# Token tiles turned to features by DMA transposes in a two-layer transformer kernel on eight cores

## What was changed

The four kinds of turn no longer use TensorE, PSUM or VectorE: SyncE issues one transposing DMA for each tile, from the normalised tile in SBUF to its place in `kst`, `fm` or `fq`. Semaphores that count these transfers (`tp`, `tt`, `tq`, one for each of the four tiles of a block) stand in place of the waits on the transposes and copies. The order list is unchanged; the turns no longer take a turn of the three F banks, which are dealt out again to the other users. SyncE waits for the normalised tile, and for the last reader of the old contents of the destination, at the turn's place in its own order.

```diff
@@ -144,7 +144,7 @@
     return seq
 
 
-USES_BANK = ("pt", "ot", "t1", "g", "u", "t2", "q", "k", "v", "s", "o", "t3", "z")
+USES_BANK = ("ot", "g", "u", "q", "k", "v", "s", "o", "z")
 NORMS = ("pa", "a1", "a2", "ap", "a3")
 
 
@@ -263,11 +263,6 @@
                 chunk += 1
             while todo and at >= place[todo[0].before.last]:
                 self.seq.append(("wl", 0, todo.pop(0).which))
-
-    def t_use(self, k):
-
-        return self.use["t" + "12"[k // 4 % 2], k // 8, k % 4].number
-
 
 class Prog:
 
@@ -357,6 +352,10 @@
         self.kvt = [sem(f"kvt{i}") for i in range(2)]
         self.qb = sem("qb")
 
+        self.tp = [sem(f"tp{i}") for i in range(4)]
+        self.tt = [sem(f"tt{i}") for i in range(4)]
+        self.tq = [sem(f"tq{i}") for i in range(4)]
+
 
         self.sd, self.pl, self.zs, self.xd, self.ch, self.pb = map(sem, "sd pl zs xd ch pb".split())
 
@@ -432,9 +431,29 @@
             e.dma_start(out=G.kvd[:, b, :, 512 + i * 128:640 + i * 128].rearrange("c p d -> p c d"),
                         in_=G.vst[i % 2][:].rearrange("p (c d) -> p c d", c=8)
                         ).then_inc(G.kvt[i % 2], 16)
+        elif kind == "pt":
+            e.wait_ge(G.vb, 4 * b + i + 1)
+            wait(e, G.kvs, 16 * b)
+            e.dma_start_transpose(out=G.kst[:, :, i * 128:(i + 1) * 128], in_=G.vst[i % 2][:]
+                                  ).then_inc(G.tp[i], 16)
+        elif kind in ("t1", "t2"):
+            k = 8 * b + 4 * (kind == "t2") + i
+            e.wait_ge(G.xb, k + 1)
+            if kind == "t2":
+                wait_filled(e, G, ("u", b, NH - 1))
+            elif b:
+                wait_filled(e, G, ("v", b - 1, 7))
+            e.dma_start_transpose(out=G.fm[:, :, i * 128:(i + 1) * 128], in_=G.xnt[k % 2][:]
+                                  ).then_inc(G.tt[i], 16)
+        elif kind == "t3":
+            e.wait_ge(G.qb, 4 * b + i + 1)
+            if b:
+                wait_filled(e, G, ("z", b - 1, 7))
+            e.dma_start_transpose(out=G.fq[:, :, i * 128:(i + 1) * 128], in_=G.xq[i % 2][:]
+                                  ).then_inc(G.tq[i], 16)
         elif kind == "ks":
             for n in range(4):
-                wait_freed(e, G, ("pt", b, n))
+                e.wait_ge(G.tp[n], 16 * (b + 1))
             e.dma_start(out=G.kvd[:, b, :, 0:512].rearrange("c p k -> p c k"),
                         in_=G.kst[:]).then_inc(G.kvs, 16)
         elif kind == "cl":
@@ -606,12 +625,6 @@
                           tile_position=(0, 64 * h))
         mm.then_inc(G.av, 1)
 
-    def turn_bf16(src, u):
-        for c in range(8):
-            mm = t.transpose(G.Fb[u.bank][:, c * 128:(c + 1) * 128], src[:, c * 128:(c + 1) * 128],
-                             G.idb[:])
-        mm.then_inc(G.pf, 1)
-
     def turn_f32(src, u):
         for i in range(4):
             mm = t.transpose(G.F[u.bank][:, i * 128:(i + 1) * 128], src[:, i * 128:(i + 1) * 128],
@@ -684,34 +697,21 @@
         if kind not in USES_BANK:
             continue
         u, loads = P.use[item], loads_of(*item)
-        if kind == "pt":
-            t.wait_ge(G.vb, 4 * b + i + 1)
-            wait_free(t, G, u)
-            turn_bf16(G.vst[i % 2], u)
-        elif kind in ("t1", "t2"):
-            k = 8 * b + 4 * (kind == "t2") + i
-            t.wait_ge(G.xb, k + 1)
-            wait_free(t, G, u)
-            turn_bf16(G.xnt[k % 2], u)
-        elif kind == "t3":
-            t.wait_ge(G.qb, 4 * b + i + 1)
-            wait_free(t, G, u)
-            turn_bf16(G.xq[i % 2], u)
-        elif kind == "ot":
+        if kind == "ot":
             t.wait_ge(G.oe, 8 * b + i + 1)
             wait_free(t, G, u)
             turn_f32(G.of[i % 2], u)
         elif kind in ("g", "u"):
             if kind == "g" and i == 0:
                 for n in range(4):
-                    wait_freed(t, G, ("t1", b, n))
+                    t.wait_ge(G.tt[n], 16 * (2 * b + 1))
             wait_weights(t, G, loads[0])
             wait_free(t, G, u)
             features(loads[0], 1024 * (kind == "u"), u)
         elif kind in ("q", "k"):
             if kind == "q" and i == 0:
                 for n in range(4):
-                    wait_freed(t, G, ("t2", b, n))
+                    t.wait_ge(G.tt[n], 16 * (2 * b + 2))
             wait_weights(t, G, loads[0])
             wait_free(t, G, u)
             features(loads[0], 1024 * (i % 2), u)
@@ -729,7 +729,7 @@
             wait_free(t, G, u)
             band_sums(b, i // 2, i % 2, u)
         elif kind == "z":
-            wait_freed(t, G, ("t3", b, i % 4))
+            t.wait_ge(G.tq[i % 4], 16 * (b + 1))
             wait_free(t, G, u)
             token_rows(G.fq, i % 4, loads, u)
 
@@ -782,14 +782,14 @@
                         op1=ALU.max).then_inc(G.ch, 1)
         v.wait_ge(G.ch, 6 * n + 6)
         if n > 1:
-            wait_filled(v, G, ("t3", (n - 2) // 4, (n - 2) % 4))
+            v.wait_ge(G.tq[(n - 2) % 4], 16 * ((n - 2) // 4 + 1))
         v.tensor_scalar(out=G.xq[n % 2][:], in0=zi, scalar1=127.0, scalar2=None,
                         op0=ALU.min).then_inc(G.qb, 1)
 
     def wait_filled_tile(k):
 
         if k > 1:
-            v.wait_ge(G.pf, P.t_use(k - 2) + 1)
+            v.wait_ge(G.tt[(k - 2) % 4], 16 * ((k - 2) // 4 + 1))
 
     def unpack(n):
         half, g = divmod(n, 2)
@@ -826,7 +826,7 @@
             n = 4 * b + i
             wait(v, G.kvt[n % 2], 16 * (n // 2))
             if n > 1:
-                wait_filled(v, G, ("pt", (n - 2) // 4, (n - 2) % 4))
+                v.wait_ge(G.tp[(n - 2) % 4], 16 * ((n - 2) // 4 + 1))
             normalise(("pa", b, i), G.vst[i % 2][:], x[:, i, :], G.vb)
         elif kind == "tu":
             if i == 0:
@@ -900,15 +900,7 @@
         u = P.use[item]
         F, Fb, freed = G.F[u.bank], G.Fb[u.bank], G.fr[u.bank]
         v.wait_ge(G.pf, u.number + 1)
-        if kind == "pt":
-            wait(v, G.kvs, 16 * b)
-            v.tensor_copy(out=G.kst[:, :, i * 128:(i + 1) * 128],
-                          in_=Fb[:, 0:1024].rearrange("p (c k) -> p c k", c=8)).then_inc(freed, 1)
-        elif kind in ("t1", "t2", "t3"):
-            fm = G.fq if kind == "t3" else G.fm
-            v.tensor_copy(out=fm[:, :, i * 128:(i + 1) * 128],
-                          in_=Fb[:, 0:1024].rearrange("p (c k) -> p c k", c=8)).then_inc(freed, 1)
-        elif kind == "ot":
+        if kind == "ot":
             part = x[:, :, i * 128:(i + 1) * 128]
             v.tensor_tensor(out=part, in0=part, in1=F[:].rearrange("p (i d) -> p i d", i=4),
                             op=ALU.add).then_inc(freed, 1)
```

## The program it belongs to

```python
# layer 0: attention without projections (16 heads of 64; queries, keys, values = x * sign(vector)),
#          sigmoid in place of softmax, causal
x = x + attn0(layernorm(x))
# layer 0: gated feed-forward, 1024 -> 3072 -> 1024, weights int32 / 127
x = x + (silu(n @ wg.T) * (n @ wu.T)) @ wd.T          # n = layernorm(x)
# layer 1: banded attention, 256 tokens wide, no softmax, then a layer norm with weights
q, k, v = split(layernorm(x) @ W_qkv + b_qkv)
x = x + layer_norm(((q @ k.T / 512) * band) @ v, ln_w, ln_b)
# layer 1: ternary weights, each token's row quantised to integers in -128..127
n = layernorm(x); s = 127 / max(abs(n), axis=-1)
x = x + (clip(round(n * s), -128, 127) / s) @ w.T + bias
```

## The kernel as it stood

| what | value |
|---|---|
| median of 3 runs | 2834.68 us (2833.56 to 2838.33) |
| the profiled execution's own time | 2842.13 us |
| its span on the slowest core (2) | 2840.6 us |
| spans of the 8 cores | 2815.9 to 2840.6 us |
| mean granted TensorE clock, core 2 | 0.928 of full speed |
| TensorE matmuls busy | 2375.6 us, 84% |
| VectorE busy | 1244.1 us, 44% |
| ScalarE busy | 1274.1 us, 45% |
| share of the chain of waits: TensorE, VectorE, DMA | 67%, 13%, 9% |
| DMA: HBM traffic over the span | 158 GB/s |
| DMA: SyncE's queue, share of 16 engines | 44.9% |

### Profiler output for the unedited kernel

The page is one execution under the profiler, slowest core; times in us unless marked ns, Lnnn a source line. Parts: engine busy times, 40 slices in busy tenths (PEclk is TensorE's granted clock), DMA queues, the critical chain, the costliest instruction groups (busy, mean ns, idle before and its releaser), DMA issues.

```text
span 2840.6 us, 44974 instructions; the slowest of 8 cores (2815.9 to 2840.6 us)
## 1 busy us (share of the span) xinstructions
PE 2375.6 (84%) x12868; PEld 939.0 (33%) x13098; DVE 1244.1 (44%) x2294; ACT 1274.1 (45%) x1564; POOL 289.7 (10%) x278
## 2 busy tenths in 40 slices
PE   2576576898889987998989988999998999968973
PEld 1232232343333333333333333333333333333431
DVE  3532235644374436534274334643336423165335
ACT  1132032333444454454665666656666576721020
POOL 0100121101010101001010010100101001010012
PEclk9688897999999998999999999999999999989996
DMA  8399884366335842466334753357533445313720
GB/s 200 60 225 217 217 192 119 102 221 191 123 99 174 243 141 72 140 216 186 127 97 164 223 173 95 112 164 226 152 113 104 132 162 189 108 49 109 255 100 30
DMA packets 175318, 427.66 MB, mean 151 GB/s; under 512 B 49008, under 2 KB 57200, under 8 KB 174960
## 3 DMA queue, kind: packets, MB, share of 16 engines
q1 hardware_dynamic: 168176, 399.59, 44.9%
q0 software_dynamic: 6912, 25.17, 6.0%
HBM read 389.04 MB, written 60.82 MB: 158 GB/s over the span
## 4 chain that ended last, share of the span: by engine, by line
PE 67%; DVE 13%; DMA 9%; issue 7%; ACT 2%; DVEq 1%; POOL 0%; SPq 0%; ACTq 0%; POOLq 0%
PE F L627 27%; PE F L651 10%; PE O L604 9%; PE S L588 8%; PE F L636 8%; DMA wb<-w 4%; DVE st L746 2%; ACT at L528 2%; DVE st L747 2%; PE F L611 1%; PE F L661 1%; PE F L617 1%; DMA kvd<-kst 1%; DVE of L860 1%; DVE xnt L757 1%
## 5 line engine op out<-in xcount | busy, mean ns | idle before, releaser
L528 ACT ACTIVATE at<-S 128x1024 bf16<-128x1024 f32 (+3 forms) x1152 | 1032.8, 951 | 915.7 <-PE S L588 913.6
L627 PE MATMUL F<-fm,w 128*128 128x512 bf16 x3954 | 959.6, 390 | 67.9 <-DVE fm L909 15.6
L627 PEld LDWEIGHTS F<-fm,w 128*128 128x128 bf16 x4096 | 384.7, 100 | 602.2 <-issue 212.2
L588 PE MATMUL S<-qh,kv 64*128 64x512 bf16 (+3 forms) x2304 | 350.7, 377 | 76.2 <-DVE qh L847 46.3
L651 PE MATMUL F<-w,h 128*128 128x512 bf16 x1485 | 360.0, 388 | 51.6 <-DMA w<-wd 28.7
L604 PE MATMUL O<-at,kv 128*64 128x512 bf16 (+3 forms) x2304 | 353.9, 388 | 58.1 <-DVE of L860 53.0
L484 POOL TENSOR_TENSOR rs<-ve,half 128x1 f32<-128x1 f32 x160 | 112.5, 703 | 2050.7 <-DVE ve L751 2050.7
L548 ACT ACTIVATE sg<-F 128x512 f32<-128x512 f32 x192 | 114.6, 597 | 335.3 <-PE F L627 327.5
L917 DVE SCALAR_TENSOR_TENSOR sg<-F,sg 128x512 f32<-128x512 f32 x192 | 132.5, 690 | 298.8 <-ACT sg L548 298.6
L651 PEld LDWEIGHTS F<-w,h 128*128 128x128 bf16 x1536 | 142.0, 99 | 253.1 <-issue 110.2
L854 DVE TENSOR_TENSOR at<-at,tri 128x256 bf16<-128x256 bf16 x256 | 79.0, 326 | 278.0 <-ACT at L528 274.9
(11 more groups left out here) (65 smaller groups left out, 1420.7 us busy)
## 6 DMA issues: line engine op xcount, KB each, us to landing
w<-wb SPq DMA_DIRECT2D x464, 512.0 KB, 4.3
kv<-kvd SPq DMA_DIRECT2D x288, 256.0 KB, 3.7
wb<-w SPq DMA_DIRECT2D x48, 512.0 KB, 12.3
x<-XIN SPq DMA_DIRECT2D x32, 512.0 KB, 5.3
XOUT<-x SPq DMA_DIRECT2D x32, 512.0 KB, 4.8
w<-wgu POOLq DMA_DIRECT2D x24, 512.0 KB, 11.5
kvd<-vst SPq DMA_DIRECT2D x32, 256.0 KB, 6.0
kvd<-kst SPq DMA_DIRECT2D x8, 1024.0 KB, 7.0
```

Of the source, the lines that this page charges most:

```text
L528: a.activation(out=G.at[g % 4][:, :, 0:n], in_=G.S[g % 2][:, :, 0:n], func=AF.Sigmoid, scale=0.5).then_inc(G.sa, 1)
L588: mm = t.matmul(G.S[g % 2][:, h, 0:512 - q0], keys[r, p % 4 * 128:p % 4 * 128 + 128], Q[r, q0:512], start=True, stop=True)
L627: mm = t.matmul(G.F[u.bank][:], weights(load)[:, w0 + dc * 128:w0 + dc * 128 + 128], G.fm[:, dc, :], start=dc == 0, stop=dc == 7)
```

## A guess before measuring

The prediction took TensorE to bound the kernel, busy for 84% of the span and carrying 67% of the chain of waits. It summed 2835 - 102 + 64 + 15 = 2812 us, with a range of 2745 to 2905 us.

## Measured

New time over old: 1.0202, so slower.

The changed kernel takes 2887.44 us (median of 4 runs, 2878.74 to 2918.71), the kernel before 2835.45 us beside it. The ratio is 1.0202, with a 95% interval of 1.0126 to 1.0279: slower by about 52 us. In some executions the cores of one die, or of both, show a lower clock than in the others and the time is clearly longer; ratios leave these out, so that experiments are told as ratios and not as medians, and rows are read from cores without it.

A forecast was written before the change was run, and what follows sets the result against it.

The forecast's parts named there:

- -102: Whole kernel: removing 1024 TensorE transposes saves about 102 us of TensorE's work, nearly all of it on the path.
- +64: Ahead of each block's first gate and query products: two 6 us landing rounds replace about 8 us, 4 us more at 16 places.
- About 15 us at the start and the end: Two more landing rounds ahead of the first keys and one ahead of the last products, about 15 us added.
- SyncE's weight and key loads stand behind its new waits, I count nothing for them: SyncE's queue: loads stand behind new waits, but rings hold five weight tiles and eight key chunks, so nothing was added.
- The rival told: Transposes land after 9 us beside weight loads: 160 us at 16 places, 25 at the ends, 2918 us; chance of slower 0.42.
- a term only at the end: Ahead of the last products, which already wait 18.8 us for `fq`: one more landing round, within the 15 us.

## Afterwards

### Why the prediction was wrong

The prediction was 2812 us, faster than before, in a range of 2745 to 2905. The kernel took 2887 us: in the range, but slower by 2.0% (1.3 to 2.8%). That it lies in the range is luck: two terms of the sum, -102 and +64, hardly came, and the largest loss had no term.

The main cause of the measured outcome: the transposes are transfers, and in the first 13% of the kernel, while weights fill the DMA engines, VectorE waits for them to land before it can reuse its two buffers. At the start this cost 10.4 us on cores 0 to 3, mostly two rounds of landing one behind the other. Ahead of block 0's queries it cost 20 us more: one transpose landed after 27.3 us and the next after 22.6 us, and TensorE was idle for 25.3 us. So these cores were 32.6 us behind by block 0's queries, of 35.8 us at the end. With only the 20 turns of the start and of the time in which weights are converted given back to TensorE, and 108 still by DMA, the ratio to the kernel before fell from 1.020 to 1.005; how much of that is the full engines and how much the wait for a landing as such was not separated. Moved to DMA alone, the turns ahead of the gate and query products (`t1`, `t2`) cost 0.6%, those of the quantised tiles (`t3`) 0.8% and those to the keys (`pt`) 0.75%, together about as much as all of them (2.0%). The Trainium skill, "DMA: Bandwidth & Descriptors", section Rules for kernel authors, says that transfers issued by different engines all run on the same 16 DMA engines; the trace agrees, since SyncE's transposes and GpSimd's weights were both late there, at a DMA share of 1.08 to 1.19.

Point by point:

- "About 102 us of TensorE's work goes, nearly all of it on the path" is the step that failed. The transposes did go, but they lay largely in time in which TensorE would have waited anyway, or the wait for the landing took their place. With `t1` and `t2` alone moved to DMA, 51 us less of work, the kernel was 16.0 us behind at block 0's queries and 16.7 us at the end, so the places in between won nothing. With 512 transposes of a constant tile added to the changed kernel, at the places of `t1` and `t2`, its ratio to before stayed where it was (1.0194 against 1.0202), and the mean span of the cores rose by about 5 us; at the places of `pt` and `t3` it was 1.0187 and 4 us. TensorE's 84% busy and its two thirds of the chain are averages over the kernel. At the two places of a block where all four tiles must be turned, the wait that ends last is VectorE's chain of statistics and normalisation: behind block 0, 12 to 14 us for four tiles ahead of the gate products and 20 to 30 us ahead of the query products. The page before showed it, as 90.6 us of idle time ahead of the transposes that read `xnt`: work behind a wait on another engine comes free when it is removed only if that wait gets shorter. The prediction named this wait, and still took the transposes behind it off the sum.
- "Two landings of 6 us at each of 16 places, 64 us": wrong too, and in the kernel's favour. In the middle of the kernel a transpose mostly lands after 3 to 7 us, and VectorE's normalisations are 3 to 5 us apart anyway. From the first normalised tile to block 4's first gate product it took 18.1 us before and 16.6 us after. So the +64 and half of the -102 belong to places where next to nothing changes.
- "About 15 us at the start and the end": the start was right in its mechanism, two more rounds of landing ahead of the first keys, and near in size, 10.4 us at the first attention (that the first transpose took 17.7 us to land cost only 3.0 us of it, since the plain stores beside it were as late before). The end did not lose a round: the last part won 10 us, of which about 9 us is the shorter wait for the quantised tiles there (35.9 us before, 27.1 us after, on core 2).
- "SyncE's weight and key loads stand behind its new waits, I count nothing for them": the rings held, as said (on core 2 TensorE waited 42.3 us for the weights `wd` and `wb` before and 37.7 us after), but the contention that mattered was that of turns with weights in the DMA engines. The 20 us lost between block 0's gate and query products (12.8 to 32.6 us behind) had no term in the sum. The rival told (a transpose lands after 9 us "beside the weight loads") had the mechanism, but spread over 16 places with 160 us, where landings of 17 to 27 us came at the start and at one place only.
- The turns of the quantised tiles had a term only at the end. They have little other work between a turn and the product that needs it. With these alone by DMA, TensorE waited 63.6 us for them where it had waited 39.7 us, and cores 0 to 3 lost 22.6 us up to block 7, of which 10.9 us came back at the end.
- Where the work removed did count: the turns to the keys stand between products that wait for nothing. With these alone by DMA the kernel won 15 us from block 1 to block 6, after it had lost 28.7 us in the start and the time in which weights are converted.

The size of the -102 was off as well. The other 512 transposes, taken at the price of those that read `xnt`, are cheaper in the trace of the kernel before:

```profile
L611 PE MATMUL F<-idb,vst 128*128 128x128 bf16 x256 | 21.6, 233 | 36.8 <-DVE vst L757 35.7 <-DVE fm L909 0.6 <-DVE x L913 0.5
L611 PE MATMUL F<-idb,xq 128*128 128x128 bf16 x256 | 21.5, 232 | 0.0
```

That makes 94 us on core 2, and such rows also count the time in which a transpose overlaps the product beside it: with no other product in flight the 1024 took 73 us on cores 0 to 3. TensorE's busy time on these cores fell from 2394 to 2336 us, by 59 us and not by 102 (means of the traces, in which some records are missing), and adding 512 back raised it by 30 us (`t1`, `t2`) and 27 us (`pt`, `t3`). Its idle time rose by 94 us: the difference is the 35.8 us. The mean granted clock of these cores fell from 0.935 to 0.921: it went to half (0.50, 1.2 GHz) while TensorE stood idle ahead of block 0's queries. How much the clock alone cost was not isolated.

### What to carry to other kernels

Before moving work to the DMA engines, look at their share of busy time at the place of each transfer, not at its mean: here 45% in the mean (SyncE's queue) hid two places with the engines full, and they made most of the result. Before counting removed work as a gain, look at what the engine waits for just ahead of it: transposes behind a 90 us wait on VectorE are no gain until VectorE's chain gets shorter. A mixed form, with the turns on TensorE at the start and while weights are converted, comes near the time of before (ratio 1.005) but not below it, and giving the quantised tiles' turns more distance to their products would be the next thing to try; it was not tried here.

### What was unexpected of the hardware

- SyncE is held for 1.23 us by the issue of a transposing transfer of 256 KB, where a plain one of the same size takes 0.36 us; and with the DMA engines full that issue took 14.3 and 18.4 us, in which SyncE issues nothing else.
- The 128 transposes made 135,159 DMA packets more (310,477 against 175,318), 1056 for each 256 KB, and took the share of SyncE's queue from 44.9% to 51.6%.
- A transposing transfer of 256 KB from SBUF to SBUF lands after 3.4 to 4.8 us in the median (3.0 us at the least), about as soon as a plain one (3.7 us from HBM and 6.0 us to HBM in the kernel before).
- With the DMA engines full it lands far later than a plain one: ahead of block 0's queries after 27.3 us, behind five weight loads of 512 KB that were asked for after it, where a plain store of 256 KB issued 1.4 us ahead of it landed after 9.1 us.
